# Cross attentions of a decoder: values and ones as stationary operand, probabilities moving, inverses by ScalarE

**Profiler page.** The page is one execution under the profiler, slowest core; times in us unless marked ns, Lnnn a source line. Parts: engine busy times, 40 slices in busy tenths (PEclk is TensorE's granted clock), DMA queues, the critical chain, the costliest instruction groups (busy, mean ns, idle before and its releaser), DMA issues.

```text
span 107.4 us, 2187 instructions; the slowest of 8 cores (106.5 to 107.4 us)
## 1 busy us (share of the span) xinstructions
PE 98.4 (92%) x689; PEld 76.6 (71%) x689; DVE 56.8 (53%) x181; ACT 46.3 (43%) x99; POOL 30.5 (28%) x37
## 2 busy tenths in 40 slices
PE   4887999999999999989999989998999998989970
PEld 1573759876979999759999937948744857963660
DVE  3447557867745132725898243874474594325231
ACT  1404575454466632478773000689510526830200
POOL 2222129200000000299983059950402100002020
PEclk9999999999999999999999999999999999999997
DMA  1999999999999910000000000000000000000000
GB/s 35 89 287 264 293 329 315 341 315 313 323 355 313 311 58 0 0 0 6 0 3 0 0 0 9 0 0 0 0 0 0 0 6 3 0 0 0 6 0 24
DMA packets 2445, 10.74 MB, mean 100 GB/s; under 512 B 393, under 2 KB 898, under 8 KB 1794
## 3 DMA queue, kind: packets, MB, share of 16 engines
q1 hardware_dynamic: 2288, 10.51, 33.0%
q10 hardware_dynamic: 146, 0.09, 0.3%
HBM read 10.53 MB, written 0.07 MB: 99 GB/s over the span
## 4 chain that ended last, share of the span: by engine, by line
PE 74%; DVE 9%; issue 5%; DMA 5%; ACT 1%; SPq 1%; POOLq 1%; POOL 1%; DVEq 0%; ACTq 0%
PE psum L324 39%; PE psum L489 5%; PE psum L544 5%; DMA lin_sb<-lin 5%; PE psum L542 5%; PE psum L662 3%; PE psum L473 2%; PE psum L563 2%; PE psum L520 2%; PE psum L727 2%; PE psum L342 2%; PE psum L555 1%; PE psum L348 1%; DVE diag L789 1%; DVE arena L786 1%
## 5 line engine op out<-in xcount | busy, mean ns | idle before, releaser
L324 PE MATMUL psum<-warm_b 128*128 128x512 bf16 x70 | 18.2, 395 | 1.7 <-DVE warm_b L818 1.5
L1320 POOL TENSOR_TENSOR rstd<-ag,half_n 128x1 f32<-128x1 f32 x6 | 3.3, 558 | 40.5 <-DVE ag L798 36.3
L324 PEld LDWEIGHTS psum<-warm_b 128*128 128x128 bf16 x70 | 6.7, 101 | 8.6 <-issue 4.0
L544 PE MATMUL psum<-v_l,p_l 128*128 128x65 f32 x48 | 9.3, 275 | 0.0
L542 PE MATMUL psum<-v_c,p_c 120*128 120x65 f32 x48 | 8.9, 267 | 0.0
L905 DVE TENSOR_REDUCE nmax<-psum 128x4 f32<-128x992 f32 x6 | 7.1, 1190 | 3.0 <-PE psum L473 2.9
L324 PE MATMUL psum<-hT,moe_sb 128*128 128x128 f32 (+1 forms) x68 | 8.3, 279 | 0.0
L324 PEld LDWEIGHTS psum<-hT,moe_sb 128*128 128x128 f32 (+1 forms) x68 | 7.8, 189 | 0.1
L542 PEld LDWEIGHTS psum<-v_c,p_c 120*128 120x128 f32 x48 | 7.5, 191 | 0.4
L1141 ACT ACT_TABLE_LOAD x5 | 6.4, 1283 | 2.4 <-DVE v L833 2.4
L544 PEld LDWEIGHTS psum<-v_l,p_l 128*128 128x128 f32 x48 | 7.3, 191 | 0.0
(11 more groups left out here) (246 smaller groups left out, 221.6 us busy)
## 6 DMA issues: line engine op xcount, KB each, us to landing
xat_sb<-xat SPq DMA_DIRECT2D x4, 512.0 KB, 8.6
ret_sb<-ret SPq DMA_DIRECT2D x1, 2048.0 KB, 29.4
xat_sb<-xat SPq DMA_DIRECT2D x1, 1280.0 KB, 14.7
down_sb<-down SPq DMA_DIRECT2D x1, 1152.0 KB, 24.1
moe_sb<-moe SPq DMA_DIRECT2D x1, 1104.0 KB, 17.6
moe_sb<-moe SPq DMA_DIRECT2D x1, 1024.0 KB, 20.7
rows_sb<-rows SPq DMA_DIRECT2D x1, 648.0 KB, 10.4
ffn_sb<-ffn SPq DMA_DIRECT2D x1, 512.0 KB, 11.5
```

What stands on the lines that cost most here:

```text
L324: return mm(out, w, m, start=True, stop=True)
L544: last = mm(out, p_l[u % 2][:, at:at + S], v_l[a][:, 4 * u + j, :], start=False, stop=True, skip_group_check=True)
L1320: P.tensor_tensor(rstd[:, 0:1], ag[:, 1:2], half_n[:], ALU.pow).then_inc(s["ln_rstd"], 1)
```

**Starting point.**

| | us |
|---|---|
| time before, median of 2 runs | 109.63 (109.62 to 109.65) |
| profiled execution, its own time | 109.07 |
| its span on the slowest core | 107.4 (cores 106.5 to 107.4) |
| TensorE matmuls busy | 98.4 (92%) |
| VectorE busy | 56.8 (53%) |
| ScalarE busy | 46.3 (43%) |
| GpSimd busy | 30.5 (28%) |
| chain that ended last, share of TensorE | 74% |

**Task.**

```python
sim = jnp.einsum('bhid,bhjd->bhij', q, k)          # 128 x 248 for each head
sim = jnp.where(full_mask[:, None, None, :], sim, max_neg)   # layer 0 only
attn = jax.nn.softmax(sim, axis=-1)
out = jnp.einsum('bhij,bhjd->bhid', attn, v)
out = out.transpose(0, 2, 1, 3).reshape(b, m, INNER)
out = jnp.einsum('bne,ed->bnd', out, Wout)         # then a layer norm in layer 0, the residual in layer 1
```

**Change tried.** Values and ones become the stationary operand: for each pair of heads a tile holds the first head's 64 value columns, 64 columns of ones and the second head's 64 value columns, and `weigh` takes 128 of these 192 as weights while the 128 probabilities of a head move. The output is transposed already, with the head's values on 64 rows and its sum on each of the other 64. ScalarE takes a logarithm of the sums on either half of the rows, which puts them on the other half, and an exponential of the negative: the inverses. VectorE multiplies each half of the rows. `turn`, its copies and the reciprocals are gone, and `project` follows pair by pair. ScalarE's `inverses` of a unit stand behind the exponentials of the next one, and ahead of the copy to `sel` (1.90 us in the trace) and the absolutes. The first table to be loaded is that of Ln instead of Exp, the ones are 64 columns instead of one, and some tiles of other stages share memory.

```diff
@@ -193,17 +195,22 @@
         aq_r, ak_r = after(t_hi, 0, S), after(t_hi, PAIRS[1] * S, KEYS)
         aq, ak = after(fold, 0, S), after(fold, PAIRS[1] * S, KEYS)

-        def layers(name, rows, heads, n):
-
-            t = sb(name, [rows, heads[0], n])
-            return [t[:, 0:h, :] for h in heads]
-
-        v_c, v_l = layers("v_c", S2, HEADS, HD + 1), layers("v_l", S, HEADS, HD + 1)
-        nmax, rsum = sb("nmax", [128, 2, 4]), sb("rsum", [128, 2, 4])
+        def layers(name, rows):
+
+            t = sb(name, [rows, PAIRS[0], 3 * HD])
+            return [t[:, 0:pairs, :] for pairs in PAIRS]
+
+        def value_slots(t):
+
+            return t.rearrange("p n (t e) -> p n t e", t=3)[:, :, 0:3:2, :]
+
+        v_c, v_l = layers("v_c", S2), layers("v_l", S)
+        nmax = sb("nmax", [128, 2, 4])
+        logs, shares = ([sb(f"{n}{i}", [128, 2 * S]) for i in range(2)] for n in ("logs", "shares"))
         diag = [sb(f"diag{i}", [S, 4, S], F32R) for i in range(2)]
         p_c = [sb(f"p_c{i}", [S2, 4 * S]) for i in range(2)]
         p_l = [sb(f"p_l{i}", [S, 4 * S]) for i in range(2)]
-        o_n, o_t = sb("o_n", [S, UNITS[0], 4 * HD]), sb("o_t", [128, PAIRS[0], S])
+        o_t = sb("o_t", [128, PAIRS[0], S])
         kx = [sb(f"kx{i}", [128, PAIRS[1], S2]) for i in range(4)]


...
@@ -536,33 +542,24 @@
                             pe.wait_ge(s["cx_v1_out"], 1)
                     if u + other >= 2:
                         pe.wait_ge(s["at_normed"], step_no(a, u + other - 2) + 1)
-                    for n, j in enumerate(2 * i + h for i in some for h in range(2)):
-                        at = (j % 2 * 2 + j // 2) * S
-                        out = bank(b)[:, n * (HD + 1):(n + 1) * (HD + 1)]
-                        mm(out, p_c[u % 2][:, at:at + S], v_c[a][:, 4 * u + j, :], start=(n == 0), stop=False,
-                           skip_group_check=True)
-                        last = mm(out, p_l[u % 2][:, at:at + S], v_l[a][:, 4 * u + j, :], start=False, stop=True,
-                                  skip_group_check=True)
+                    for n, i in enumerate(some):
+                        for h in range(2):
+                            at, wide_ = (2 * h + i) * S, slice(h * HD, h * HD + 128)
+                            out = bank(b)[:, (h * len(some) + n) * S:(h * len(some) + n + 1) * S]
+                            mm(out, v_c[a][:, 2 * u + i, wide_], p_c[u % 2][:, at:at + S], start=(n == 0 and h == 0),
+                               stop=False, skip_group_check=True)
+                            last = mm(out, v_l[a][:, 2 * u + i, wide_], p_l[u % 2][:, at:at + S], start=False, stop=True,
+                                      skip_group_check=True)
                     last.then_inc(s["at_weighed"], 1)

-                def turn(g):
-
-                    b, pairs = TURNS[a][g]
-                    u, i = divmod(pairs[-1], 2)
-                    pe.wait_ge(s["at_max"], unit_no(a, units - 1) + 1)
+                def project(p):
+                    u, i = divmod(p, 2)
+                    if p == 0 and a == 0:
+                        pe.wait_ge(s["o0_in"], 16)
                     pe.wait_ge(s["at_normed"], step_no(a, u, i if u == units - 1 else 0) + 1)
-                    for at, p in enumerate(pairs):
-                        last = tr(bank(b)[:, at * S:(at + 1) * S], o_n[:, p // 2, p % 2 * 128:(p % 2 + 1) * 128], ident)
-                    last.then_inc(s["at_turned"], 1)
-
-                def project(g):
-                    if g == 0 and a == 0:
-                        pe.wait_ge(s["o0_in"], 16)
-                    pe.wait_ge(s["at_turned_out"], turn_no(a, g) + 1)
-                    for p in TURNS[a][g][1]:
-                        last = mm(bank(2, D), o_t[:, p, :], part(w, table, "o", p * D, D), start=(a == 0 and p == 0),
-                                  stop=(p == PAIRS[a] - 1), skip_group_check=True)
-                    if g == len(TURNS[a]) - 1:
+                    last = mm(bank(2, D), o_t[:, p, :], part(w, table, "o", p * D, D), start=(a == 0 and p == 0),
+                              stop=(p == PAIRS[a] - 1), skip_group_check=True)
+                    if p == PAIRS[a] - 1:
                         last.then_inc(s["at_out"], 1)

                 for u in range(3 if a == 0 else units):
...
@@ -580,18 +577,10 @@

                     lay(bank(2, D), res[3][:])

-                early = len(TURNS[a]) - 2
-                for g in range(early - 1):
-                    turn(g)
-                weigh(units - 1, (0,))
-                turn(early - 1)
-                weigh(units - 1, (1,))
-                turn(early)
-                project(0)
-                turn(early + 1)
-                for g in range(1, early + 1):
-                    project(g)
-                project(early + 1)
+                for i in range(2):
+                    weigh(units - 1, (i,))
+                for p in range(PAIRS[a]):
+                    project(p)


             pe.wait_ge(s["at_fold_out"], 2)
...
@@ -917,13 +906,14 @@
                 def normalise(u, some=range(2)):

                     other = u == units - 1 and some[0] == 1
-                    dve.wait_ge(s["at_weighed"], step_no(a, u, other) + 1)
-                    n = 2 * len(some)
-                    o = split(bank(6 + (u + other) % 2, n * (HD + 1)), n)
-                    r = rsum[:, u % 2, 2 * some[0]:2 * some[0] + n]
-                    link(V.reciprocal(r, o[:, :, HD:HD + 1].rearrange("p h o -> p (h o)")))
-                    out = o_n[:, u, some[0] * 128:(some[0] + len(some)) * 128]
-                    mul(split(out, n), o[:, :, 0:HD], each(r, HD)).then_inc(s["at_normed"], 1)
+                    step, n = step_no(a, u, other), len(some)
+                    dve.wait_ge(s["at_shares"], step + 1)
+                    for h in range(2):
+                        half = slice(h * HD, (h + 1) * HD)
+                        o = split(bank(6 + (u + other) % 2, rows=half)[:, h * n * S:(h + 1) * n * S], n)
+                        last = mul(o_t[half, 2 * u + some[0]:2 * u + some[0] + n, :], o,
+                                   split(shares[step % 2][half, 0:n * S], n))
+                    last.then_inc(s["at_normed"], 1)

                 if a == 0:
                     for u in range(3):
...
@@ -1231,20 +1221,35 @@
                     queries(u)
                 for i in range(units // 2):
                     act.wait_ge(s["at_v"], 2 * a + i + 1)
-                    A(v_l[a][:, 8 * i:8 * i + 8, 0:HD], split(bank(6 + i), 8), ACT.Copy).then_inc(s["at_v_out"], 1)
+                    A(value_slots(v_l[a][:, 4 * i:4 * i + 4, :]), head_slots(bank(6 + i), 4), ACT.Copy)\
+                        .then_inc(s["at_v_out"], 1)
+
+                def inverses(u, some=range(2)):
+
+                    other = u == units - 1 and some[0] == 1
+                    step, n = step_no(a, u, other), len(some) * S
+                    b, log, share_ = 6 + (u + other) % 2, logs[step % 2], shares[step % 2]
+                    act.wait_ge(s["at_weighed"], step + 1)
+                    for h in range(2):
+                        A(log[h * HD:(h + 1) * HD, 0:n], bank(b, rows=slice((1 - h) * HD, (2 - h) * HD))[:, h * n:(h + 1) * n],
+                          ACT.Ln).then_inc(s["at_logs"], 1)
+                    if step >= 2:
+                        act.wait_ge(s["at_normed"], step - 1)
+                    act.wait_ge(s["at_logs"], 2 * step + 2)
+                    A(share_[:, 0:n], log[:, 0:n], ACT.Exp, scale=-1.0).then_inc(s["at_shares"], 1)
+
                 for u in range(units):
                     exponentials(u)
+                    if u:
+                        inverses(u - 1)
                     if a == 0 and u == 1:
                         repeater()
                     if a == 0 and u == 2:
                         absolutes()
+                for i in range(2):
+                    inverses(units - 1, (i,))
                 if a == 1:
                     load_table(ACT.Gelu)
-                for g, (b, pairs) in enumerate(TURNS[a]):
-                    act.wait_ge(s["at_turned"], turn_no(a, g) + 1)
-                    n = len(pairs)
-                    A(o_t[:, pairs[0]:pairs[0] + n, :], split(bank(b, n * S), n), ACT.Copy)\
-                        .then_inc(s["at_turned_out"], 1)

             cross(0)

```

More of the change, by code:

```diff
@@ L111 @@
     "at_v", "at_v_out", "at_guard", "at_max", "at_diag", "at_scores",
-    "at_probs", "at_weighed", "at_normed", "at_turned", "at_turned_out", "at_out",
+    "at_probs", "at_weighed", "at_logs", "at_shares", "at_normed", "at_out",
     "mo_logits", "mo_sig", "mo_w", "mo_wt", "mo_wt_out", "mo_gate", "mo_up", "mo_silu", "mo_h", "mo_spread",
@@ L167, in build_program @@
         warm_b, warm = sb("warm_b", [128, 128], BF16), sb("warm", [1, len(TABLES)])
-        q_n, q_f = sb("q_n", [D, S]), sb("q_f", [D, S])
-        k_n, k_f, v_1 = sb("k_n", [S, D]), sb("k_f", [S, D]), sb("v_1", [S, D + 1])
```

(21 more changed lines are left out.)

**Forecast.** TensorE was taken to bound both cross attentions. Terms 0.6 + 0.45 + 0.3 us, less some slack behind the first attention, gave +1.2 us on 109.63: 110.8 us, range 109.7 to 112.0.

**Effect.** Change in run time: +3.1%.

The kernel became slower: 113.0 us (112.33 to 113.46, 11 runs) against 109.53 us, ratio 1.0311 with a 95% interval of 1.0272 to 1.035. By the ratio that is 3.4 us more, where 1.2 us were forecast. The profiled execution took 112.86 us, its slowest core 111.3 us.

The account below looks back on a forecast made before the run.

Parts of the forecast that it names:

- The direction and the place: Both cross attentions: most of the removed transpositions' saving does not come back, through longer inverses and the last half's bank wait.
- the price of the loop: End of each cross attention: statistics begin later because the last half waits for the bank, +0.6 us first, +0.45 us second.
- Weighing of the last half: Last unit's second half: weighing ends about 41.3 us after a bank free near 40.4, and 95.4 after about 94.5.
- slack behind the first attention: After the first cross attention: some unsized slack taken off the sum of 0.6, 0.45 and 0.3 us, leaving +1.2 us.
- The pace of 128 moving columns: Weighing on TensorE, 96 passes with 128 columns instead of 65: between 0 and 1.2 us, likely 0.3 on the chain.
- The late exponential of the last unit: First attention, ScalarE's order: the last exponential begins about 0.7 us later, still hardly late for TensorE.
- The price of ScalarE's part: Inverses on ScalarE: two logarithms and an exponential, about 1.1 us by the 0.38 us of a 128x256 activation.
- the gain of the removed transpositions: Both cross attentions: 12 transpositions removed, some 2.6 us of TensorE, and the copies behind them.
- the forecast's strongest rival: Bank free as early as TensorE reaches it, removed transpositions count in full, last loop costs little: 108.2 us; no separate chance given.

**Why the prediction was wrong.**

The main cause of the measured outcome is the wait for a bank of PSUM, the memory that TensorE writes its results to. With the change the second half of the last unit of each cross attention is weighed in a bank that the unit ahead of it still holds, and the loop that frees a bank had grown from a reciprocal and one product to two logarithms, an exponential and two products. In the second attention the bank came free 2.47 us after the unit's last weighing pass (94.58 to 97.05 us), and TensorE stood idle for 1.38 us of that; in the first attention it stood idle for 1.04 us. With a free bank for this half and nothing else altered, 1.18 and 1.31 us came back, 2.5 of the 3.35 us by which both attentions had become longer, and the ratio to the kernel before fell from 1.031 to 1.009.

**The direction and the place: right.** It was forecast that most of what the removed transpositions save would not come back, since the inverses are a longer loop through ScalarE and the last half waits for the bank. This is where three quarters of the time went, on every core, and the stretch between the attentions kept its 47.8 us.

**The failing step: the price of the loop, forecast as +0.6 us in the first attention and +0.45 in the second. Measured were 1.68 and 1.67.** Three parts of it were too small, alike in both:

- The bank was to be free at 40.4 and 94.5 us. With the start of each attention's weighing laid on that of the kernel before, that happened at 40.85 and 94.97 us, 0.45 and 0.47 later. The logarithms with the exponential took 1.29 us where 1.1 were assumed, and the products 0.86 where 0.8 were. The handovers between the engines took 0.32 us, 0.08 from TensorE to ScalarE, 0.10 to VectorE and 0.14 back to TensorE; in the second attention the forecast time of the bank leaves room for about 0.1 of them.
- Weighing of the last half was priced at the steady 0.22 us for each pair of passes, 0.9 us. It took 1.14. The four pairs start 0.30, 0.22, 0.23 and 0.22 us apart, so the first pair behind the wait costs only some 0.07 us more. The other 0.17 us is the run-out: the last pair ends about that long after TensorE has started its next work (98.02 us), and ScalarE's logarithms start only behind that end (98.28 us).
- Behind it, the first attention was said to be bound by eight projections, 2.05 us to the statistics. Seven of the eight were done early and the last waited for the loop: 2.46 us. In the second attention 1.95 us were assumed and 2.45 measured.

These make 0.45 + 0.24 + 0.41 = 1.10 us too little in the first attention (1.08 against the rounded +0.6) and 0.47 + 0.25 + 0.50 = 1.22 in the second. The 0.15 us that the forecast took off as slack behind the first attention can't be seen either: the two attentions alone are 3.35 us longer, and the whole kernel 3.4.

**The pace of 128 moving columns: a term of 0.3 us that was not there.** A pair of passes took 0.22 us with 65 columns and 0.22 with 128, and a whole unit, from its first weighing pass to the work behind it, 1.71 us with either (27.99 to 29.70 us before, 28.36 to 30.07 after). The forecast had set the term between the transposition's pace, 0.11 us a pass, and the projection's, 0.125 and so 12 to 14% more where 10% was said; the lower end held. The term worked against the error: without it the forecast would have been further off.

**The late exponential of the last unit: its delay right, its effect on TensorE not quite.** It started 0.8 us later, as forecast (0.7). But it was to be hardly late for TensorE, which waited 0.49 us for it. That cost little only because the wait for the bank behind it ends later anyway: with the absolutes (1.5 us of other ScalarE work) moved into an idle stretch of ScalarE the exponential was in time, the wait for the bank grew from 1.04 to 1.60 us, and the first attention gained 0.17 us. The Trainium skill, page "TensorE: Matmul & The Clock Gate", section "Architectural detail: the array is 16× 32×32, not 1× 128×128", states that ScalarE and VectorE take their instructions strictly in order; this trace agrees: ScalarE had no idle time ahead of the late exponential, which began right behind the absolutes at 37.64 us, where before the change it had waited 0.72 us for its scores.

**The price of ScalarE's part could have been taken from its size.** The Trainium skill, page "ScalarE: Activation LUTs", section "What ACT_TABLE_LOAD costs", gives an activation with immediate scale and bias 186 ns and 0.833 ns for each element of a row, whatever the function. An estimate from that page is 0.40 us for 256 elements and 0.29 for 128. The traces have 0.38 to 0.42 and 0.28 to 0.31 us.

**Where the gain of the removed transpositions is.** With a free bank and with the exponential of the inverses left out, which a right result needs, the kernel ran at 0.9946 (0.9927 to 0.9965) of the time before, both attentions together 0.60 us shorter. The transpositions had been priced at 2.6 us of TensorE, as if each were two passes like a matmul. Each is one: TensorE's instructions fell from 689 to 677, by the 12 transpositions, and at 0.44 us for four passes that is 1.3 us. Of this 0.6 us can be seen where the bank is free and the loop short; in the first attention TensorE then still starts the last unit's weighing 0.51 us behind the pair before it, where a stream has 0.22, for the late exponential. The price stood in no term of the forecast sum, but the forecast's strongest rival (108.2 us, the transpositions counting in full) used it. What is left of the loss with a free bank alone (0.50 and 0.35 us) is by the trace ScalarE's queue of three sets of inverses, 3.28 us with hardly a break in the second attention; leaving out the exponentials as well took 0.82 and 0.64 us more off the two attentions.

**What to carry to other kernels.**

When a change moves work between engines, add up the whole loop that frees a buffer, handovers and the run-out of the last matmul included, and set it against the work that covers it at the end of the stage, where the least is left. Here 2.47 us stood against about 1.1 us of other work, and the steady state showed none of it. If the loop is the longer one, look first for a buffer that has already become free: one more bank gave back three quarters of the loss.

**What the hardware showed that was not expected.**

- A 32-bit transposition is one pass of 0.11 us, where a 32-bit matmul of the same size is two, 0.22 us.
- With weights changed for each matmul, 65 and 128 moving 32-bit columns take the same time: 0.22 us a pair of passes.
- The first pair of passes after a wait shows as 0.46 us in the chain of waits, against 0.22 in a stream. Most of that is the way the chain counts: it gives the first pair its whole length, and each later one only what it adds to the end of the one ahead. By the starts, the next pair follows 0.30 us behind the first and 0.22 us behind each later one, at a granted clock of 1.00 in that stretch (97.0 to 98.2 us), the 2.4 GHz level.
- An activation over 64 rows and 256 columns (0.38 us) costs as much as one over 128 rows, so two halves of the rows cost two activations. The same holds for VectorE's products: 0.42 and 0.44 us for 64x256, against 0.42 for a product of 128x256 before.
